# A macaron layer (FFN, state-space mixer, FFN) on eight cores: the order of the steps on all four compute engines laid out anew

**Profiler page.** How to read it: one execution, slowest core, us unless ns; L and a number is a source line. 1 busy time by engine, 2 the same in 40 slices (tenths; PEclk the granted TensorE clock), 3 DMA queues, 4 the chain that set the end, 5 groups by cost and what they waited for, 6 DMA issues and landing times.

```text
span 240.3 us, 6145 instructions; the slowest of 8 cores (237.2 to 240.3 us)
## 1 busy us (share of the span) xinstructions
PE 199.7 (83%) x1889; PEld 126.7 (53%) x1889; DVE 174.7 (73%) x421; ACT 177.8 (74%) x355; POOL 158.3 (66%) x178
## 2 busy tenths in 40 slices
PE   0147899997999998968796569989999999589893
...
DVE  0099866885399998799969999996678586525441
ACT  0446899977989989779868798979889768406660
POOL 6022798798797899989994007659799946504541
PEclk9999999999999999999999999999999999959999
...
GB/s 110 295 271 261 64 94 3 0 3 0 0 5 0 0 0 4 0 3 3 0 4 0 0 1 4 0 0 3 0 4 4 3 3 3 4 0 3 3 3 87
DMA packets 9456, 7.47 MB, mean 31 GB/s; under 512 B 4752, under 2 KB 8528, under 8 KB 9424
## 3 DMA queue, kind: packets, MB, share of 16 engines
...
...
## 4 chain that ended last, share of the span: by engine, by line
PE 44%; issue 15%; POOL 13%; DVE 12%; ACT 9%; DMA 4%; POOLq 0%; ACTq 0%; DVEq 0%; SPq 0%
PE bank L536 11%; DMA x<-x_in 4%; PE bank L570 4%; PE bank L1209 4%; PE bank L723 4%; PE bank L1071 3%; PE bank L769 3%; PE bank L1172 2%; PE bank L714 2%; DVE xc_light L996 2%; POOL xc_light L904 2%; PE bank L700 2%; DVE statsF L460 2%; ACT xn_mixer L499 1%; POOL xnT L860 1%
## 5 line engine op out<-in xcount | busy, mean ns | idle before, releaser
L536 PE MATMUL bank<-shared,w12T 128*128 128x512 f16 x176 | 41.3, 379 | 0.2 <-DVE shared L635 0.2
L996 DVE SCALAR_TENSOR_TENSOR xc_light<-bank,cw,xc_light 128x509 f32<-128x509 f32 (+2 forms) x45 | 33.3, 740 | 0.4 <-issue 0.2
L723 PE MATMUL bank<-xnT,wi 128*128 128x512 f16 x126 | 29.8, 379 | 2.0 <-DVE seam L969 1.9
L674 POOL TENSOR_TENSOR shared<-shared 128x512 f16<-128x512 f32 (+1 forms) x24 | 27.7, 1159 | 5.1 <-ACT shared L668 4.4
L536 PEld LDWEIGHTS bank<-shared,w12T 128*128 128x128 f16 x176 | 16.9, 98 | 17.6 <-issue 1.0
L659 DVE SCALAR_TENSOR_TENSOR shared<-bank,shared 128x512 f32<-128x512 f32 (+1 forms) x24 | 16.4, 684 | 12.7 <-ACT shared L650 11.5
L570 PE MATMUL bank<-w3T,shared 128*128 128x256 f16 (+1 forms) x192 | 24.2, 272 | 0.7 <-POOL shared L674 0.7
L1227 ACT ACTIVATE XB<-xdt 32x128 f32<-32x128 f32 x64 | 19.7, 308 | 3.2 <-PE bank L1172 2.5
L570 PEld LDWEIGHTS bank<-w3T,shared 128*128 128x128 f16 (+1 forms) x192 | 18.4, 97 | 6.6 <-issue 1.6
L904 POOL TENSOR_TENSOR xc_light<-xc_light,g 128x512 f32<-128x512 f32 x15 | 19.0, 1276 | 3.3 <-ACT g L898 3.3
L723 PEld LDWEIGHTS bank<-xnT,wi 128*128 128x128 f16 x126 | 12.0, 98 | 14.9 <-issue 3.7
...
## 6 DMA issues: line engine op xcount, KB each, us to landing
...
```

The costliest lines, as they stand in the source:

```text
L536: ins = nc.tensor.matmul(dst[0:n, :], w12T[:, k, col:col + n], xsplit[f][j][:, k, 0:pass_tokens(f)], start=(k == 0 and j == 0), stop=(k == ...
L674: nc.gpsimd.tensor_tensor(low, src, high, ALU.subtract).then_inc(hlo_ready, 1)
L723: ins = nc.tensor.matmul(dst[:], wi16[jw][:, k, col:col + P], xnT[:, jx, k, :], start=(i == 0), stop=(i == len(PRODUCTS) - 1))
L996: ins = nc.vector.scalar_tensor_tensor(out=dst[:, shift:], in0=src[:, 0:UNIT - shift], scalar=cw[:, n, tap:tap + 1], in1=dst[:, shift:], o ...
```

**Starting point.**

| | before |
|---|---|
| time, median of 3 | 240.93 us (240.86 to 242.42) |
| profiled execution, its own time | 241.88 us |
| span of its slowest core (the eight: 237.2 to 240.3) | 240.3 us |
| PE (TensorE matmul) busy | 199.7 us, 83% |
| DVE (VectorE) busy | 174.7 us, 73% |
| ACT (ScalarE) busy | 177.8 us, 74% |
| POOL (GpSimd) busy | 158.3 us, 66% |

**Computes.**

```python
def reference(...):                      # x: (2, 2048, 256) float32
    x = x + 0.5 * ffn(layernorm(x), w1, w2, w3)
    x = x + mixer(layernorm(x), W_in, conv_w, conv_b, A_log, D, dt_bias, norm_w, W_out, mup)
    x = x + 0.5 * ffn(layernorm(x), w1, w2, w3)
    return x

def ffn(x, w1, w2, w3):                  # w1, w2: 704 x 256, w3: 256 x 704
    q = lambda w: clip(round(w / (mean(abs(w)) + 1e-8)), -1, 1)
    return (sigmoid(x @ q(w1).T) * (x @ q(w2).T)) @ q(w3).T

def mixer(h, ...):                       # 64 heads of 8 channels, state of 128
    z, xBC, dt = split(h @ W_in * mup, [512, 512 + 768])
    xBC = silu(conv_b + causal_conv(xBC, conv_w, taps=4))
    x, B, C = split(xBC)
    dt = softplus(dt + dt_bias); dA = exp(-dt * exp(A_log))
    # scan over the tokens:
    #   state = state * dA + (dt * x) outer B;   y = state . C
    g = (y + D * x) * silu(z)
    return (g * rsqrt(mean(g * g) + 1e-5) * norm_w) @ W_out
```

**Modification.** Only the four lists in ORDER are written anew: the same steps on the same engines, each with the same instructions, in another order. The bank of PSUM of each front step follows from the tensor list by the same rule as before. The lists are long, and most of their lines differ in small swaps of neighbours; the lines below are those of the start, of the tail, and of the steps that move far (`dmat` and `w3last` on ScalarE, `abs.2` at its start, `xdt.0` and `zsilu` on VectorE). The vector engine's `quant.0` now stands ahead of `var.F.0`; on the vector engine `gate.3` now stands ahead of `fin.2`; the tensor engine's `turn.3` and `out.3` each stand one `up` chunk earlier.

```diff
--- before.py
+++ after.py
...
 ORDER = {
     "tensor": parsed("""
-        wsum.0 keep.0 wsum.1 T.0.0 T.0.1 wsum.2 keep.1 keep.2 up.0.0 T.1.0 up.0.1 T.1.1 up.0.2 up.0.3 down.0.0
...
-        skipx.3 yoff.3 T.4.0 diag.3 T.4.1 out.2 up.4.0 up.4.1 turn.3 up.4.2 out.3 up.4.3 up.4.4 down.4.0
-        down.4.1 tt.0 up.4.5 tt.1 down.4.2 down.4.3 up.5.0 up.5.1 down.4.4 up.5.2 up.5.3 down.4.5 up.5.4 up.5.5
-        down.5.0 down.5.1 down.5.2 down.5.3 down.5.4 down.5.5
+        wsum.0 wsum.1 keep.0 keep.1 T.0.0 T.0.1 keep.2 wsum.2 up.0.0 T.1.0 up.0.1 T.1.1 up.0.2 up.0.3 down.0.0
...
+        yst.3 yoff.3 T.4.0 diag.3 T.4.1 out.2 up.4.0 turn.3 up.4.1 out.3 up.4.2 up.4.3 tt.0 up.4.4 up.4.5 tt.1
+        down.4.0 down.4.1 down.4.2 up.5.0 up.5.1 down.4.3 up.5.2 up.5.3 down.4.4 up.5.4 down.4.5 down.5.0 up.5.5
+        down.5.1 down.5.2 down.5.3 down.5.4 down.5.5
...
     "vector": parsed("""
-        stats.F.0 thr.0 aggr.F.0 var.F.0 quant.0 thr.1 quant.1 stats.F.1 aggr.F.1 var.F.1 xlo.0.0 xlo.0.1 thr.2
-        quant.2 hid.0.0 stats.F.2 hid.0.1 aggr.F.2 var.F.2 hid.0.2 stats.F.3 hid.0.3 aggr.F.3 hid.0.4 winorm
...
-        conv.3.5.3 zsilu.0 xdt.0 zsilu.1 state.2 g.0 m.0 t2.0 xdt.1 t1.0 g.1 xdt.2 s.0 y.0 t1.1 gate.0 t2.1 m.1
-        s.1 xdt.3 zsilu.3 g.2 zsilu.2 ms.0 y.1 t1.2 gate.1 m.2 t2.2 fin.0 s.2 ms.1 y.2 gate.2 fin.1 stats.F.4
-        aggr.F.4 var.F.4 g.3 t1.3 m.3 t2.3 xlo.4.0 ms.2 xlo.4.1 y.3 fin.2 gate.3 stats.F.5 hid.4.0 aggr.F.5 ms.3
-        var.F.5 hid.4.1 hid.4.2 fin.3 stats.F.6 aggr.F.6 var.F.6 hid.4.3 xlo.5.0 hid.4.4 xlo.5.1 hid.4.5 hid.5.0
...
+        stats.F.0 thr.0 aggr.F.0 quant.0 var.F.0 thr.1 quant.1 stats.F.1 aggr.F.1 var.F.1 xlo.0.0 xlo.0.1 thr.2
+        quant.2 hid.0.0 hid.0.1 stats.F.2 hid.0.2 aggr.F.2 var.F.2 hid.0.3 stats.F.3 hid.0.4 winorm aggr.F.3
...
+        conv.3.4.3 xwl.2.0 xwl.2.1 conv.3.5.0 xwl.2.2 xwl.2.3 conv.3.5.1 conv.3.5.2 conv.3.5.3 xdt.0 state.2
+        zsilu.0 zsilu.1 g.0 t1.0 m.0 t2.0 xdt.1 s.0 g.1 y.0 gate.0 t1.1 t2.1 m.1 xdt.2 zsilu.2 g.2 zsilu.3 s.1
+        y.1 gate.1 ms.0 m.2 t2.2 t1.2 fin.0 xdt.3 ms.1 y.2 gate.2 fin.1 stats.F.4 aggr.F.4 var.F.4 s.2 g.3 m.3
+        t1.3 t2.3 xlo.4.0 ms.2 y.3 xlo.4.1 gate.3 fin.2 stats.F.5 ms.3 aggr.F.5 var.F.5 hid.4.0 hid.4.1 fin.3
...
     "scalar": parsed("""
-        abs.0 abs.1 apply.F.0 abs.2 xhi.0.0 xhi.0.1 apply.F.1 sig.0.0 xhi.1.0 sig.0.1 hhi.0.0 xhi.1.1 hhi.0.1
...
-        hhi.2.2 dts.0.2 c.0.1 dts.0.3 dts.0.4 sig.2.3 dts.0.5 dts.0.6 dts.0.7 c.0.2 sig.2.4 hhi.2.3 csig.0.0
-        sig.2.5 c.0.3 csig.0.1 hhi.2.4 dmat sig.3.0 csig.0.2 hhi.2.5 c.0.4 hhi.3.0 apply.M.1 sig.3.1 csig.0.3
...
-        xhi.4.1 sig.4.0 sqr.3 gt.3 hhi.4.0 sig.4.1 w3last sig.4.2 hhi.4.1 hhi.4.2 sig.4.3 apply.F.5 sig.4.4
...
+        abs.0 abs.1 abs.2 apply.F.0 xhi.0.0 xhi.0.1 apply.F.1 sig.0.0 xhi.1.0 sig.0.1 hhi.0.0 hhi.0.1 sig.0.2
...
+        dts.3.4 dts.3.5 dts.3.6 dts.3.7 dts.2.2 dts.2.3 B.1.0 dts.2.4 c.2.1 dts.2.5 dts.2.6 c.2.2 dts.2.7 c.2.3
+        c.2.4 dmat c.3.0 stack.0 decays.0 decays.1 decays.2 decays.3 csig.2.0 c.3.1 csig.2.1 c.3.2 csig.2.2
+        csig.2.3 csig.2.4 decays.4 decays.5 decays.6 decays.7 c.3.3 decays.8 decays.9 c.3.4 decays.10 decays.11
...
+        csig.3.5 decays.14 decays.15 decays.16 decays.17 decays.18 decays.19 btok.0 xb.0 z.3.2 btok.1 xb.1 z.3.3
+        gt.0 btok.2 sqr.0 xb.2 sqr.1 gt.1 xb.3 gt.2 btok.3 apply.F.4 xhi.4.0 sqr.2 xhi.4.1 sqr.3 gt.3 sig.4.0
...
     "gpsimd": parsed("""
-        make.0 make.1 make.2 pow.F.0 pow.F.1 wimup xlo.1.0 make.3 hlo.0.0 pow.F.2 hlo.0.1 xlo.1.1 hlo.0.2
...
+        make.0 make.1 pow.F.0 pow.F.1 make.2 wimup hlo.0.0 xlo.1.0 make.3 hlo.0.1 pow.F.2 hlo.0.2 xlo.1.1
...
```

More of the change, by code:

```diff
@@ L99 @@
-        bg.0 decays.18 decays.19 yst.0 skipx.0 xt.1 yoff.0 z.3.2 bg.1 tds.0 xt.2 diag.0 yst.1 yoff.1 z.3.3 tds.1
-        skipx.1 xt.3 bg.2 turn.0 diag.1 yst.2 out.0 yoff.2 skipx.2 tds.2 turn.1 diag.2 out.1 bg.3 yst.3 turn.2
-        skipx.3 yoff.3 T.4.0 diag.3 T.4.1 out.2 up.4.0 up.4.1 turn.3 up.4.2 out.3 up.4.3 up.4.4 down.4.0
-        down.4.1 tt.0 up.4.5 tt.1 down.4.2 down.4.3 up.5.0 up.5.1 down.4.4 up.5.2 up.5.3 down.4.5 up.5.4 up.5.5
-        down.5.0 down.5.1 down.5.2 down.5.3 down.5.4 down.5.5
+        wsum.0 wsum.1 keep.0 keep.1 T.0.0 T.0.1 keep.2 wsum.2 up.0.0 T.1.0 up.0.1 T.1.1 up.0.2 up.0.3 down.0.0
@@ new lines @@
+        up.0.4 down.0.1 up.0.5 wnorm.0.0 down.0.2 up.1.0 down.0.3 T.2.0 up.1.1 down.0.4 T.2.1 up.1.2 down.0.5
+        up.1.3 up.1.4 down.1.0 up.1.5 T.3.0 down.1.1 T.3.1 down.1.2 up.2.0 up.2.1 t.0.0 t.0.1 down.1.3 up.2.2
+        down.1.4 down.1.5 dt.0.0 c.0.0 c.0.1 up.2.3 up.2.4 c.0.2 down.2.0 down.2.1 up.2.5 c.0.3 up.3.0 c.0.4
+        up.3.1 down.2.2 down.2.3 up.3.2 down.2.4 t.1.0 up.3.3 t.1.1 down.2.5 seg.0.0 up.3.4 X.0.0 X.0.1 up.3.5
+        X.0.2 dt.1.0 X.0.3 c.1.0 c.1.1 down.3.0 c.1.2 down.3.1 down.3.2 down.3.3 down.3.4 down.3.5 t.2.0 c.1.3
@@ new lines @@
+        B.0.0 c.1.4 t.2.1 ds.0.0 t.3.0 t.3.1 dt.2.0 seg.1.0 dt.3.0 X.1.0 X.1.1 c.2.0 X.1.2 X.1.3 B.1.0 c.2.1
+        c.2.2 c.2.3 c.2.4 c.3.0 decays.0 decays.1 c.3.1 decays.2 decays.3 c.3.2 decays.4 decays.5 ds.1.0 c.3.3
+        decays.6 decays.7 ct.2.0 decays.8 decays.9 c.3.4 decays.10 decays.11 seg.2.0 decays.12 decays.13 X.2.0
+        decays.14 B.2.0 X.2.1 decays.15 c.3.5 X.2.2 X.2.3 z.3.0 z.3.1 ds.2.0 xt.0 decays.16 decays.17 bg.0
+        decays.18 decays.19 yst.0 skipx.0 yoff.0 tds.0 z.3.2 xt.1 bg.1 diag.0 yst.1 xt.2 yoff.1 skipx.1 z.3.3
@@ L104 @@
+        bg.2 tds.1 turn.0 diag.1 out.0 yoff.2 yst.2 xt.3 turn.1 skipx.2 diag.2 out.1 bg.3 tds.2 skipx.3 turn.2
+        yst.3 yoff.3 T.4.0 diag.3 T.4.1 out.2 up.4.0 turn.3 up.4.1 out.3 up.4.2 up.4.3 tt.0 up.4.4 up.4.5 tt.1
+        down.4.0 down.4.1 down.4.2 up.5.0 up.5.1 down.4.3 up.5.2 up.5.3 down.4.4 up.5.4 down.4.5 down.5.0 up.5.5
+        down.5.1 down.5.2 down.5.3 down.5.4 down.5.5
     """),
     "vector": parsed("""
-        stats.F.0 thr.0 aggr.F.0 var.F.0 quant.0 thr.1 quant.1 stats.F.1 aggr.F.1 var.F.1 xlo.0.0 xlo.0.1 thr.2
@@ L122 @@
-        conv.3.0.1 conv.3.1.1 dts.2.15 conv.3.0.2 conv.3.1.2 conv.3.2.0 dts.2.16 conv.3.0.3 conv.3.2.1
-        conv.3.3.0 conv.3.1.3 state.1 conv.3.3.1 conv.3.2.2 conv.3.3.2 conv.3.4.0 conv.3.2.3 conv.3.3.3
-        conv.3.4.1 w.2 conv.3.4.2 conv.3.4.3 xwl.2.0 xwl.2.2 conv.3.5.0 xwl.2.1 conv.3.5.1 xwl.2.3 conv.3.5.2
-        conv.3.5.3 zsilu.0 xdt.0 zsilu.1 state.2 g.0 m.0 t2.0 xdt.1 t1.0 g.1 xdt.2 s.0 y.0 t1.1 gate.0 t2.1 m.1
-        s.1 xdt.3 zsilu.3 g.2 zsilu.2 ms.0 y.1 t1.2 gate.1 m.2 t2.2 fin.0 s.2 ms.1 y.2 gate.2 fin.1 stats.F.4
@@ L127 @@
-        aggr.F.4 var.F.4 g.3 t1.3 m.3 t2.3 xlo.4.0 ms.2 xlo.4.1 y.3 fin.2 gate.3 stats.F.5 hid.4.0 aggr.F.5 ms.3
-        var.F.5 hid.4.1 hid.4.2 fin.3 stats.F.6 aggr.F.6 var.F.6 hid.4.3 xlo.5.0 hid.4.4 xlo.5.1 hid.4.5 hid.5.0
-        hid.5.1 hid.5.2 hid.5.3 hid.5.4 res.4 hid.5.5 res.5
+        stats.F.0 thr.0 aggr.F.0 quant.0 var.F.0 thr.1 quant.1 stats.F.1 aggr.F.1 var.F.1 xlo.0.0 xlo.0.1 thr.2
+        quant.2 hid.0.0 hid.0.1 stats.F.2 hid.0.2 aggr.F.2 var.F.2 hid.0.3 stats.F.3 hid.0.4 winorm aggr.F.3
@@ new lines @@
+        hid.0.5 var.F.3 hid.1.0 setup hid.1.1 hid.1.2 res.0 hid.1.3 stats.M.0 aggr.M.0 var.M.0 hid.1.4 wilo.0
+        hid.1.5 wilo.1 hid.2.0 hid.2.1 res.1 hid.2.2 stats.M.1 conv.0.0.0 conv.0.0.1 conv.0.1.0 conv.0.0.2
+        conv.0.0.3 conv.0.1.1 aggr.M.1 conv.0.1.2 hid.2.3 conv.0.1.3 conv.0.2.0 conv.0.2.1 hid.2.4 conv.0.2.2
+        conv.0.2.3 hid.2.5 dts.0.8 conv.0.3.0 dts.0.9 var.M.1 dts.0.10 dts.0.11 dts.0.12 conv.0.4.0 dts.0.13
+        hid.3.0 conv.0.3.1 conv.0.3.2 hid.3.1 dts.0.15 conv.0.3.3 conv.0.4.1 conv.0.4.2 conv.0.4.3 dts.0.16
@@ new lines @@
+        hid.3.2 hid.3.3 res.2 w.0 xwl.0.0 xwl.0.1 xwl.0.2 stats.M.2 xwl.0.3 aggr.M.2 hid.3.4 var.M.2 conv.1.0.0
+        conv.1.0.1 conv.1.0.2 conv.1.0.3 conv.1.1.0 conv.1.1.1 conv.1.1.2 conv.1.1.3 dts.1.8 conv.1.2.0 hid.3.5
+        conv.1.2.1 dts.1.9 conv.1.2.2 dts.1.10 conv.1.2.3 dts.1.11 dts.1.12 res.3 stats.M.3 conv.1.3.0 aggr.M.3
+        dts.1.13 var.M.3 conv.1.3.1 conv.1.4.0 dts.1.15 dts.1.16 conv.1.4.1 conv.1.3.2 conv.1.3.3 conv.1.4.2
+        conv.1.4.3 xnlo.3.0 xnlo.3.1 state.0 dts.3.0 dts.3.1 w.1 xwl.1.1 xwl.1.0 conv.2.0.0 xwl.1.3 conv.2.0.1
@@ new lines @@
+        xwl.1.2 dts.3.8 conv.2.0.2 dts.3.9 conv.2.0.3 dts.3.10 conv.2.1.0 dts.3.11 conv.2.1.1 dts.3.12
+        conv.2.1.2 dts.3.13 dts.2.8 dts.3.14 dts.2.9 dts.3.15 dts.2.10 dts.3.16 dts.2.11 dts.3.17 dts.2.12
+        conv.2.2.0 stack.1 dts.2.13 conv.2.1.3 conv.2.2.1 dts.2.15 conv.2.2.2 conv.2.3.0 conv.2.2.3 conv.2.4.0
+        conv.2.3.1 conv.2.4.1 conv.2.3.2 conv.2.4.2 conv.2.3.3 conv.3.0.0 conv.2.4.3 conv.3.1.0 conv.3.0.1
+        conv.3.1.1 conv.3.0.2 conv.3.2.0 conv.3.1.2 conv.3.0.3 conv.3.1.3 dts.2.16 conv.3.2.1 state.1 conv.3.3.0
@@ new lines @@
+        conv.3.2.2 conv.3.3.1 conv.3.2.3 conv.3.3.2 conv.3.4.0 conv.3.3.3 conv.3.4.1 ct.2.0 conv.3.4.2 w.2
```

(9 more changed lines are left out.)

40 lines of the change are left out of this document (20 added, 20 removed).

**Predicted.** PE was taken to bound most of the span (83% busy), DVE the stretch from 130 to 145 us. 240.93 + 0.9 (start) - 1.2 (tail) - 0.6 (middle) = 240.0 us, range 236.8 to 243.0.

**Outcome.** The kernel now needs 1.0% more time.

| | before | after |
|---|---|---|
| time, median of 4 runs each | 240.90 us | 243.64 us |
| range of the runs | 240.77 to 242.42 | 243.31 to 244.30 |
| after / before, 95% interval | | 1.0103 (1.0057 to 1.0149) |
| profiled execution, its own time | 241.88 us | 243.53 us |
| spans of its eight cores | 237.2 to 240.3 us | 235.0 to 242.0 us |

The spans lie further apart than before: seven cores end at 235.0 to 240.6 us, the eighth at 242.0, and the metric is the slowest. Some executions of every version are slower as a whole (one die's clock is lower, or the time is over 1.5% above the fastest), and they are left out of all ratios and means. Later runs of the kernel before (24 that count) give 237.4 us for the mean of all core spans and 241.1 us for the time; the four runs of the changed kernel have a mean core span of 239.3 us and a time of 243.7 us.

What follows compares the result with a forecast made beforehand.

Steps and rivals of the forecast that it cites:

- 0.9 us lost at the start: `quant.0` ahead of `var.F.0` delays the first normalisation, so unit 1's transposes begin near 27.0 us instead of 26.08.
- 1.2 us won in the tail: `turn.3` and `out.3` come one `up` chunk sooner; `out.3` starts near 218.2 us instead of 219.37.
- 0.6 us won in the middle: A guess: small swaps and the moved `dmat` gain 0.6 us from PE waits between 100 and 145 us.
- `abs.2` fits in ScalarE's wait: At the start, `abs.2` ahead of the first normalisation fits into the time in which ACT waited for it.
- `out.2` keeps its 3.57 us: In the tail, `out.2` still takes 3.57 us at a fallen clock, as the order just ahead is nearly the same.
- The strongest way to the slower side: First unit's 0.9 us stays, last FFN's waits eat the tail's gain, DVE waits 1.6 us where it bounds: about 243.4 us.
- the forecast's first sentence: Whole kernel: the change moves no work between engines, so it can only remove or add waits.

Runs made afterwards that it cites:

- the one move made against it: Changed kernel with the old start, and VectorE's `dts.0.15` two convolution steps later: 1.0092 (1.0053 to 1.0131) of the time before.

**Why the forecast was wrong.**

The forecast was 240.0 us by 0.9 us lost at the start, 1.2 us won in the tail and 0.6 us won in the middle; 243.64 us was measured, beyond the range. The step that failed is the gain of 0.6 us in the middle, and it had been a guess; the middle lost time instead.

**The middle.** It was said that its swaps are small, that they win 0.6 us from waits of PE between 100 and 145 us, and that VectorE, with 14.84 of 15 us busy from 130 to 145 us, leaves an order almost nothing to give. Not all swaps are small: beside `dmat`, which moves 66 places later in ScalarE's list, `ct.2.0` moves 13 places later in the tensor list and 19 in the vector list, and `dts.2.15` 15 places earlier. With the new middle and tail but the old start the kernel took 1.0080 (1.0036 to 1.0125) of the time before, and the new tail alone 0.9996 (0.9962 to 1.0030), the new start alone 1.0019 (0.9985 to 1.0052). The new order of the middle is the main cause of the measured 1.0103. Two things are seen in it. First, it is longer on a core whose clock stays up. The way from the transposes of the mixer's unit 0 to those of unit 2 takes 52.7 us instead of 50.6, and from there to the transposes of unit 3 11.2 instead of 8.7; about 2 us are won back ahead of unit 0 and behind unit 3. Over the whole way from the third `up` to the end of the last `down`, such cores took 203.4 to 204.5 us with the new tail alone and 204.6 to 205.1 us with the new middle and tail, about 1.1 us more. On core 3 before, PE waited 1.7 us at most at one place between 78 and 112 us, for VectorE's seam:

```profile
PE bank L759 <- DVE seam L969: 1.7, 1, 1.7
PE bank L723 <- DVE seam L969: 0.3, 1, 0.3
```

and after the change twice, 2.1 and 2.5 us (waits of PE, core 3; us in total, times, longest):

```profile
PE bank L723 <- DVE seam L969: 3.2, 2, 2.5
PE bank L700 <- DVE seam L969: 2.1, 1, 2.1
```

Second, on 13 of 32 traced cores with the new middle the stretch from unit 0 to unit 2 took longer still, up to 56.3 us, with the granted clock at half for some microseconds behind these waits; with the old middle none of 24 cores did. Over all timed executions the mean granted clock is 0.986 with either middle, but a core with a clock below 0.985 was 1.2 us longer than one that kept its clock with the old middle, and 2.7 us longer with the new. So about the same loss of clock goes with twice the loss of time. That such falls come on some cores and not on others fits the slowest core of eight moving away from the mean one. This is a comparison between cores, and no run removed the falls or the waits ahead of them, so how the 1.0% divides between the two is not shown. Nor is it shown whether the banks of PSUM have a part, which follow from the tensor list and so were placed anew with it.

Middle and tail together are nearly even where nothing disturbs them: from the third `up` to the end of the last `down` a core whose clock stays up takes 204.6 to 204.9 us after and 204.5 us before. The new order is worse on average. In the profiled executions fewer falls lie in the tail (seven of the eight cores had one there before, three after) and more between 84 and 112 us.

**The start.** It was said that `quant.0` ahead of `var.F.0` holds up the first normalisation and through it the transposes of unit 1 by 0.9 us. With the start alone changed, the normalisation did slip, by 2.0 us from the landing of x in the mean of the eight cores, and the first `up` by 0.4 us (12.6 us against 12.2). But PE had been idle for 0.77 us ahead of the transposes of unit 1, which wait for the second normalisation, and that took the delay up: they began 14.6 us after the landing of x instead of 14.7. The term was forecast as 0.9 us and measured as nothing on the mean core. That `abs.2` fits in ScalarE's wait held on most cores; on the slowest one of the changed kernel, ScalarE waited 3.47 us for the load of w3. Taking `abs.2` back behind the normalisation did not make the changed kernel faster (1.0122 of the time before, 1.0048 to 1.0197, from three runs). A late start is more frequent with the new start: the third `up` began 18.6 us or more after the landing of x on 8 of 24 traced cores, and on 3 of 40 with the old one. With the start alone changed the time was still 1.0019 of that before, so the start holds at most half of the loss (the interval ends at 1.0052).

**The tail.** It was said that `turn.3` and `out.3` come one chunk sooner and win 1.2 us. On cores whose clock stayed up, the way from `out.2` to `out.3` took 4.09 us instead of 4.96 with the new tail, 0.87 us less. The mechanism was right, and the size was a little too large: the forecast took its price for an `up` chunk, 1.2 us, from a place where the clock had fallen, and with the clock up a chunk took 0.87 us. On the time of the kernel this gave nothing that can be measured (0.9996, 0.9962 to 1.0030), though the mean core was 0.6 us faster. The forecast that `out.2` keeps its 3.57 us held on one core only: it took that on four of the eight cores before and on one after, where five took 1.89 us.

**The strongest way to the slower side** was named in the forecast: VectorE left waiting in the stretch that it bounds, 1.6 us, 243.4 us in all. That it came out near the measured time is luck: from the transposes of unit 3 to `yst.0`, where that stretch lies, the changed kernel was 0.7 us faster on cores whose clock stayed up, and the 0.9 us at the start wasn't there. Ahead of it VectorE was seen less in a wait than in longer instructions, and this also goes past the forecast's first sentence, that an order only removes or adds waits. The steps of softplus that it runs from SBUF to SBUF (L927, L941) took 3.5 us more in all on core 3 of the changed kernel, one of them 2.67 us where it had taken 1.00. It began 1.08 us behind a GpSimd instruction and ended 0.15 us after the last of the three that ran beside it. The Trainium skill, in "SBUF — State Buffer", section "SBUF: two separate sides", says that the pair of ports which VectorE and GpSimd share is an exclusive lock, taken by a GpSimd operation or by a VectorE operation in a two-port mode or with two inputs in SBUF (then only against a GpSimd operation that reads SBUF), and that the later of the two fully blocks. The trace agrees for this one, with 0.29 us beside an idle GpSimd and 2.67 us beside a busy one; but beside a small GpSimd power (128x4, 1.02 us, begun 0.16 us ahead) the same step also took 0.29 us. That this is what makes PE wait longer wasn't settled: the one move made against it left the instruction at 2.35 us. With the first half of the middle in its old order these instructions were as short as before, and the kernel still took 1.0109 of the time, with other waits.
